# Reordering the constants' load, the writer groups, the weight folds and one softmax sum in a fused attention and routing kernel

## What was changed

The load of the large constants (identity, masks) is issued once the third piece of the projection weights has landed; the small columns that are wanted early go ahead, with two columns more (`eps`, `one`), and ScalarE's first activation waits for those alone. The six groups of last writers and the index steps run one tile later on VectorE, and the transposes and copies of the indices one tile later on TensorE and ScalarE; the load of the sources is issued after two more stores. The fold parts of weights 1 and 2 are cut in halves by `ks` and spread over more `attend` steps, and their copies come later. In a turn VectorE does the fifth pair's masks (steps 8 and 9) between the two softmax sums of the self-attention, and that pair's divisions after the second.

```diff
-            sp.dma_start(ar.tensor[:, CONST - 1 - SN:CONST], a["consts"][:, CONST - 1 - SN:CONST]).then_inc(s_lens, 16)
+            sp.dma_start(ar.tensor[:, CONST - 3 - SN:CONST], a["consts"][:, CONST - 3 - SN:CONST]).then_inc(s_lens, 16)
...
-            sp.dma_start(ar.tensor[:, 0:CONST - 1 - SN], a["consts"][:, 0:CONST - 1 - SN]).then_inc(s_consts, 16)
+            sp.wait_ge(s_wqkv[KD - 2], 16)
+            sp.dma_start(ar.tensor[:, 0:CONST - 3 - SN], a["consts"][:, 0:CONST - 3 - SN]).then_inc(s_consts, 16)
...
+            store_kv(9, 1)
+            store_q(7, 1)
             sp.wait_ge(s_src, 1)
...
-            store_kv(9, 1)
-            store_q(7, 1)
...  # tensor engine
+            project(14, 7, 0)
+            turn_queries(12, 0)
             pe.wait_ge(s_pre, PRE_IDX)
             (transposes of the indices)
-            two_tiles(6)
+            project(15, 7, 1)
+            turn_queries(13, 1)
...
-            def fold(n, banks, parts):
+            def fold(n, banks, parts, ks=range(KD)):
                 for m in parts:
-                    for k in range(KD):
+                    for k in ks:
...
+            fold(1, (2, 3, 0, 1), (3,), (0, 1))
             attend(0, 1)
-            fold(1, (2, 3, 0, 1), (3,))
+            fold(1, (2, 3, 0, 1), (3,), (2, 3))
             attend(0, 2)
             pe.wait_ge(folded_act, 2)
             fold(2, (2, 3, 0, 1), (0,))
             attend(0, 3)
-            fold(2, (2, 3, 0, 1), (1,))
+            fold(2, (2, 3, 0, 1), (1,), (0, 1))
             attend(0, 4)
+            fold(2, (2, 3, 0, 1), (1,), (2, 3))
             pe.wait_ge(folded_dve, 2)
-            fold(2, (2, 3, 0, 1), (2,))
+            fold(2, (2, 3, 0, 1), (2,), (0, 1))
             attend(0, 5)
-            fold(2, (2, 3, 0, 1), (3,))
+            fold(2, (2, 3, 0, 1), (2,), (2, 3))
             attend(0, 6)
+            fold(2, (2, 3, 0, 1), (3,), (0, 1))
             attend(0, 7)
+            fold(2, (2, 3, 0, 1), (3,), (2, 3))
             attend(0, 8)
...  # scalar engine: indices copied after norms(14), not before squares(14); copy_folded(2) after attend 7, not 5
-            act.wait_ge(s_consts, 32)
+            act.wait_ge(s_lens, 32)
             nc.scalar.activation(warm, eps, ACT.Sqrt)
...  # vector engine: t == 2, 2 + GROUPS, 10, 11, 12 become 3, 3 + GROUPS, 11, 12, 13; copy_folded(2) two pairs later
-                if 2 <= t < 2 + GROUPS:
-                    last_writers(t - 2)
+                if 3 <= t < 3 + GROUPS:
+                    last_writers(t - 3)
...
-                for j in range(PT):
-                    (sum and reciprocal of j)
-                if ahead >= 1:
-                    attend(d + 1, 4)
+                sum_self(d, 0)
+                if ahead >= 1:
+                    for s in (8, 9):
+                        mask_scores(d + 1, s)
+                sum_self(d, 1)
+                if ahead >= 1:
+                    for s in (8, 9):
+                        divide_probs(d + 1, s)
```

More of the change, by code:

```diff
@@ L612, in _ @@
             pe.transpose(bank[6][:, 4 * B:5 * B], idx_f[0:B, 2, 0:P], ident[0:B, 0:B]).then_inc(s_idx_t, 1)
-            two_tiles(6)
-            def fold(n, banks, parts):
+            project(15, 7, 1)
+            turn_queries(13, 1)
+            def fold(n, banks, parts, ks=range(KD)):
                 for m in parts:
-                    for k in range(KD):
+                    for k in ks:
                         mm = pe.matmul(bank[banks[m]][:], w_c_t[:, k, m * P:(m + 1) * P], (w_a_q, w_a_k, w_a_v)[n][:, k, :],
                                        start=(k == 0), stop=(k == KD - 1))
-                if parts[-1] == KD - 1:
+                if parts[-1] == KD - 1 and ks[-1] == KD - 1:
                     mm.then_inc(folded, 1)
@@ L1070, in _ @@
             two_tiles(6)
+            squares(14, 7, 0, False)
+            copy_queries(12, 6, 0)
+            norms(14, 7, 0)
             act.wait_ge(s_idx_t, 1)
@@ L1076, in _ @@
                 nc.scalar.copy(fresh_idx[r], bank[6][r, 4 * B:5 * B].rearrange("p (q b) -> p b q", b=2)[:, b]).then_inc(s_idx, 1)
-            two_tiles(7, False)
+            squares(15, 7, 1, False)
+            copy_queries(13, 6, 1)
+            norms(15, 7, 1)
             for u in range(2):
@@ L1202, in _ @@
             copy_folded(1, (2, 3))
-            for m in range(2, 6):
+            for m in range(2, 8):
                 attend(0, 0, m)
             copy_folded(2, (2, 3))
-            for m in range(6, 9):
-                attend(0, 0, m)
+            attend(0, 0, 8)
             copy_keys(1, 0, (2, 3), (0, 1, 2))
@@ L1422, in _ @@
                 invert(t, t % 2)
-                if t == 2:
+                if t == 3:
                     dve.wait_ge(s_win_in, 48)
-                if 2 <= t < 2 + GROUPS:
-                    last_writers(t - 2)
-                if t == 2 + GROUPS:
+                if 3 <= t < 3 + GROUPS:
+                    last_writers(t - 3)
+                if t == 3 + GROUPS:
                     join_writers()
-                if t == 10:
+                if t == 11:
                     index_blocks()
                     index_shift(3)
-                if t == 11:
+                if t == 12:
                     index_shift(2)
                     index_shift(1)
-                if t == 12:
+                if t == 13:
                     index_shift(0)
@@ L1485, in subtract_top, with sum_self @@
                 nc.vector.tensor_tensor(rows, rows, top_a[:, j].unsqueeze(2).to_broadcast([P, 2 * HP, T]), ALU.subtract).then_inc(sa_sub.sem, 1)
+            def sum_self(d, j):
+                dve.wait_ge(sa_exp.sem, sa_exp.at(d, j + 1))
+                nc.vector.tensor_reduce(sum_a[:, j], pa[:, j].rearrange("p h b t -> p (h b) t"), AX.X, ALU.add).then_inc(sa_sum.sem, 1)
+                dve.wait_ge(sa_sum.sem, sa_sum.at(d, j + 1))
+                nc.vector.reciprocal(rec_a[:, j], sum_a[:, j]).then_inc(sa_rec.sem, 1)
             def add_residual(d, j):
@@ L1580, in _ @@
             copy_folded(1)
-            for m in range(2, 6):
+            for m in range(2, 8):
                 attend(0, m)
             copy_folded(2)
-            attend(0, 6)
-            attend(0, 7)
             attend(1, 0)
```

## The program it belongs to

```python
# 1. x (32, 64, 512): attention over a paged key/value cache, window 256, 8 heads, 4 key heads, width 64
q, k, v = rms(x @ Wq.T), rms(x @ Wk.T), x @ Wv.T;  q, k = rope(q, pos), rope(k, pos)   # pos = kv_lens + t
k_blocks[blk, :, off] = k;  v_blocks[blk, :, off] = v           # block tables may name a block twice: last writer wins
a = softmax(mask(q @ k_all.T * SCALE)) @ v_all;  a = a @ Wo_c.T
# 2. causal self-attention over a, 16 heads of 32, and the residual
x = x + (softmax(causal((a @ Wq_a.T + bq) @ (a @ Wk_a.T + bk).T / sqrt(32))) @ (a @ Wv_a.T + bv)) @ Wo_a.T + bo
# 3. one of 16 experts (512 x 512) per sequence
h = x @ W[id] + b[id]
# 4. the 8 best tokens of each sequence by h @ w_router: attention, gated MLP, gated sum
h[idx] = gate * block(h[idx]) + (1 - gate) * h[idx]
out = x + h
```

## The kernel as it stood

| what | value |
|---|---|
| measured time, median of 3 | 980.65 us (980.32 to 981.8) |
| profiled execution: its time, its span | 977.1 us, 975.3 us |
| TensorE (PE) busy | 907.2 us (93%) |
| VectorE (DVE) busy | 559.2 us (57%) |
| ScalarE (ACT) busy | 393.5 us (40%) |
| GpSimd (POOL) busy | 307.5 us (32%) |
| granted TensorE clock, mean | 0.98 |
| PE in the chain that ended last | 72% |
| PE idle before line 656, for ACT line 1110 | 1.6 us |
| one fold part (8 matmul records of line 619) | 3.6 us |
| reciprocal behind the second sum (line 1544) | 0.26 us |

### Profiler output for the unedited kernel

One profiled execution on the slowest core, in us unless ns is written; L12 is line 12 of the kernel. 1 busy time (PEld: TensorE's weight loads), 2 busy tenths in 40 slices (PEclk: granted clock), 3 DMA queues, 4 the chain that ended last, 5 costly groups with the idle time before them and its releaser, 6 DMA issues.

```text
span 975.3 us, 16803 instructions
## 1 busy us (share of the span) xinstructions
PE 907.2 (93%) x5242; PEld 558.7 (57%) x5242; DVE 559.2 (57%) x1372; ACT 393.5 (40%) x1424; POOL 307.5 (32%) x325
## 2 busy tenths in 40 slices
PE   6799998979999999999999999999984998999996
PEld 2344444557666666676476576666651445748862
DVE  5597851426738648458458377385463674606950
ACT  2678873434534534544435345344221014702100
POOL 6400046274354543562563564540203000000000
PEclk9899999979999999999999999999997999999998
DMA  6655342037236246246256264360764542023320
GB/s 203 186 183 171 143 162 79 12 104 229 68 122 218 74 147 212 56 155 210 80 171 191 88 220 119 137 214 1 239 258 162 203 145 105 1 87 143 120 83 22
DMA packets 48548, 134.64 MB, mean 138 GB/s; under 512 B 16011, under 2 KB 16107, under 8 KB 41058
## 3 DMA queue, kind: packets, MB, share of 16 engines
q1 hardware_dynamic: 30848, 97.62, 29.0%
q0 software_dynamic: 12576, 23.64, 8.5%
q10 hardware_dynamic: 5042, 12.33, 3.7%
HBM read 128.75 MB, written 21.55 MB: 154 GB/s over the span
## 4 chain that ended last, share of the span: by engine, by line
PE 72%; DVE 7%; issue 3%; ACT 2%; DMA 1%; POOL 0%; DVEq 0%; ACTq 0%; POOLq 0%
PE bank L683 6%; PE bank L754 6%; PE bank L974 6%; PE bank L909 6%; PE bank L692 6%; PE bank L739 6%; PE bank L711 5%; PE bank L656 4%; PE bank L667 4%; PE bank L645 4%; PE bank L619 4%; PE bank L960 3%; PE bank L996 3%; PE bank L702 3%; DVE arena L1542 2%
## 5 line engine op out<-in xcount | busy, mean ns | idle before, releaser
L585 PE MATMUL bank<-arena 128*128 128x512 f32 x256 | 116.5, 607 | 14.4 <-DMA arena<-in_w_qkv 8.3
L1104 ACT ACTIVATE arena<-arena 128x320 f32<-128x320 f32 x128 | 71.1, 560 | 111.3 <-DVE arena L1454 110.6
L1717 POOL DMA_INDIRECT arena<-kv_new,arena x80 | 80.5, 1006 | 35.0 <-issue 22.7
L585 PEld LDWEIGHTS bank<-arena 128*128 128x128 f32 x256 | 48.4, 195 | 72.3 <-issue 62.8
L1454 DVE CUSTOM_DVE_ANT_0 arena<-bank,arena 128x320 f32<-128x320 f32 x128 | 58.3, 489 | 45.9 <-PE bank L645 28.8
L1717 POOL DMA_INDIRECT arena<-in_cache,arena x64 | 65.8, 1028 | 29.5 <-issue 16.0
L1110 ACT COPY arena<-bank 128x384 f32<-128x384 f32 x128 | 60.0, 482 | 35.3 <-PE bank L667 35.0
L1823 POOL DMA_INDIRECT out<-arena x2 | 2.0, 1011 | 215.8 <-DVE arena L1708 215.8
L1774 POOL TENSOR_TENSOR arena<-arena 128x512 f32<-128x512 f32 x16 | 25.4, 1585 | 127.5 <-DVE arena L1513 127.5
L1756 POOL TENSOR_SCALAR arena<-arena 128x320 f32<-128x320 f32 x32 | 45.1, 1409 | 64.5 <-DVE arena L1454 61.0
L1464 DVE TENSOR_SCALAR arena<-arena 128x320 f32<-128x320 f32 x128 | 62.0, 485 | 4.5
(11 more groups left out here) (191 smaller groups left out, 1660.5 us busy)
## 6 DMA issues: line engine op xcount, KB each, us to landing
arena<-in_w_exp SPq DMA_DIRECT2D x32, 1024.0 KB, 8.6
xh_rows<-arena SPq DMA_DIRECT2D x16, 512.0 KB, 2.7
arena<-in_f_qkv SPq DMA_DIRECT2D x8, 1024.0 KB, 9.6
arena<-in_w_main ACTq DMA_DIRECT2D x10, 512.0 KB
arena<-in_x_t ACTq DMA_DIRECT2D x16, 256.0 KB, 2.8
kv_new<-arena SPq DMA_DIRECT2D x16, 256.0 KB, 2.1
q_turned<-arena SPq DMA_DIRECT2D x16, 256.0 KB, 2.3
arena<-q_turned SPq DMA_DIRECT2D x16, 256.0 KB, 3.5
```

The lines of the kernel that those rows point to most:

```text
L585: mm = pe.matmul(bank[2 * u + part][:], x_in[:, u, k, :], w_qkv[:, k, 512 * part:512 * part + 512], start=(k == 0), stop=(k == KD - 1))
L1104: nc.scalar.activation(cols, cols, ACT.Exp, bias=neg_c[:, s % 4:s % 4 + 1], scale=-1.0, accum_out=sum_c[:, s % 4:s % 4 + 1]).then_inc(expe ...
L1717: return pool.indirect_dma_start(out=dst, out_offset=None, in_=table, in_offset=bass.IndirectOffsetOnAxis(ap=idx, axis=0), bounds_check=to ...
```

## Forecast, written ahead of the run

The prediction took TensorE to set the time, busy for 907.2 of 975.3 us. Its terms: 980.65 - 7.3 - 3.5 - 0.4 + 0.6 = 970.05, said as 970.0 us, with a range of 967.0 to 974.5.

## On the chip

Faster: a run takes 1.2% less time than it did.

The changed kernel takes 969.22 us (968.31 to 971.11, 4 runs), the kernel before 981.22 us beside it: a ratio of 0.9881, with a 95% interval of 0.9863 to 0.9898, so 12.0 us less. The profiled execution of after took 969.18 us, with a span of 967.4 us. That of before took 977.1 us, 4.1 us under its own median of 981.22, so the two traces differ by only 7.9 us of span; the last part on why the prediction held says where such a difference can sit.

What follows compares the result with a forecast made beforehand.

Steps and rivals of the forecast that it cites:

- The masks of the fifth pair: In the seven steady turns: masks ahead of the second softmax sum end TensorE's 7.5 us wait for VectorE; 7.3 us gained.
- The fold pieces: In turn 0: half folds fill TensorE's waits of 1.87 and 1.6 us, gathered rows still awaited; 3.5 us gained.
- The start and the gathers: Before the turns: large constants off the projection weights' way gain 0.4 us; index copies and cached gathers 7.7 us later lose 0.6.

## Looking back

### Why the prediction held, and where its terms were off

The forecast was 970.0 us, within 967.0 to 974.5, with 0.94 for faster by over 0.2%. Measured were 969.22 us and a ratio of 0.9881 (0.9863 to 0.9898).

**The main cause** is that TensorE, which sets the time, lost waits in two places: seven waits for VectorE's masks (7.5 us) and the waits in turn 0 that fold pieces now fill (1.87 us once, 1.6 us in two pieces). With the fold pieces alone the kernel took 975.94 us for 981.44, 5.1 us less by its ratio of 0.9948 (0.9931 to 0.9964). With the new order of the sums alone it took 977.24 us, 4.2 us less by 0.9957 (0.9940 to 0.9974). The constants alone gave a ratio of 1.0001 (0.9986 to 1.0015), the writer groups alone (last writers and index steps one tile later) 0.9996 (0.9983 to 1.0008). The four add up to 9.6 us (5.1 + 4.2 + 0.4 - 0.1), the whole to 12.0; each has an interval of some 1.2 to 1.7 us either way. So the 2.4 us between may be scatter. That two parts help each other isn't excluded, since no kernel with two of them was run.

**The masks of the fifth pair: right mechanism, mis-sized term.** The forecast was that the masks end 1.4 us earlier, more than TensorE's wait of 7.5 us over seven turns, that the divisions move little, and that 7.3 us is gained. The wait vanished whole. In the sixth turn, the same to 0.03 us in all traces of one order, TensorE's next scores started 1.33 us earlier. But the turn fell only from 67.41 to 66.40 us, since 0.33 us was given back at the weighing of the self-attention's values: VectorE's divisions ended only 0.65 us earlier. There TensorE waits for VectorE's divisions and for its copies of the transposed probabilities, which stand in VectorE's list behind the second sum. Two more kernels with the new order, in which only the second sum moves further back, show that it is these. With the sum behind the divisions the weighing started 39.87 us into the turn for 39.46, and with the sum behind the copies too at 39.13. (The latter turn still took 67.20 us, as TensorE met the late sum in two later waits; the two kernels took 978.04 and 976.62 us for 981.00.) The seven turns went from 474.60 to 469.36 us in the traces, 5.2 us, and the part alone measured 4.2 us (2.6 to 5.9). What the term left out is the next thing that VectorE owes: nearly the whole wait was taken for the gain.

**The fold pieces: right waits, the clock left out.** The forecast was 3.5 us: the waits of 1.87 and 1.6 us filled, and the rows gathered for turn 1 still last, since their gathers start only 3.7 us earlier. The traces bear out each: both waits are gone, the wait for the gathered rows stayed at 2.5 us, and the turning of those keys starts 4.3 us earlier, 0.7 of it from the stage ahead. The part alone gave 5.1 us (3.5 to 6.8), so the time by itself doesn't exclude the forecast of 3.5. The traces show that TensorE's clock adds to it. With the old order TensorE worked 3.37 of 6.00 us around the start of the attention, and in five of six traces its granted clock fell behind that from 2.4 to 1.2 GHz for a while (0.80 on average over the next 12 us in one). What took 4.37 us without the fall then took 5.58 to 7.10 us. With the new order it worked 5.24 of 6.00 us there, in the kernel with the fold pieces alone, and the clock stayed at 1.00 in both traces. The trace that the prediction was made from is the one in which the clock had not fallen, so it couldn't be read there. From the first scores of turn 0 to the key columns of turn 1 the kernel with the fold pieces alone took 115.61 us, for 119.79 in that trace and 121.24 and 121.40 in two whose clock had fallen.

The clock falls again a little later, behind the wait of 2.5 us for the gathered rows, and there in all eight traces: twelve products take 1.55 us for 0.88, and the 32 of the next key columns 8.65 to 10.18 us, where they take 7.1 to 7.2 in later turns. That wait is left by the change, and so is this cost. The page "TensorE: Matmul & The Clock Gate" of the Trainium skill (section "What's actually happening") describes a gate with these two levels, set by how busy the engine has been in windows that run on regardless of the kernel. By that rule the same idle time can cost one execution and not another; the traces agree, with 0 to 2.7 us for the same code at the first fall.

**The start and the gathers: next to nothing, as forecast, but not by the terms.** The forecast was 0.4 us gained by the constants' load and 0.6 us lost by gathers that start 7.7 us later. The cached gathers started 6.6 us later (135.61 us for 129.03), the fresh ones 1.3 us later, and TensorE turned the first keys without a wait for them, so nothing was lost. The large constants did get out of the way of the projection weights: the wait for their later pieces, 0.33 to 0.90 us in five of the six traces with the constants loaded as before, is in neither of the two others, and TensorE waits for ScalarE instead, whose third tile hangs on the window blocks. The page "DMA: Bandwidth & Descriptors" of the Trainium skill (section "Issuing engines are not separate DMA queues") says that loads issued by different engines interleave on the same 16 engines; the vanished wait agrees. The whole change started the third pair of projections at 44.28 us for 45.31, but with the constants alone it started at 45.74 and with the writer groups alone at 46.28. The seven other traces start it at 45.31 to 46.28 us, so they differ among themselves by nearly as much. Over all eight the first weights landed at 7.20 to 8.12 us and the small tables at 8.73 to 9.84, both earliest in the trace of the whole change. So the 1.0 us isn't put down to a part; whether chance or the two parts together gave it stays open.

**Why the total came out right.** One term was 2 to 3 us too large (7.3 for 5.2 in the traces and 4.2 measured alone) and another about 1.6 us too small (3.5 for 5.1 measured alone), and they partly cancel. That the total lies within 1 us of the measured time is in part luck.

**Why the two traces show less than the times.** The profiled execution of before took 977.1 us for a median of 981.22. It escaped the clock's first fall in turn 0: to the key columns of turn 1 it took 119.79 us, where two traces with the same order of folds and sums took 121.24 and 121.40. Its last turn took 64.49 us, where six traces with the same code there took 65.08 to 65.48; behind the same wait of 2.63 us the clock fell in those six (64 products in 3.16 to 3.63 us) and not in it (2.08 us). The spans of the kernels with only the constants and only the writer groups moved were 979.6 and 980.2 us, for 975.3, though their median times were no different from before.

### What to carry to other kernels

When a wait of the bounding engine is taken away, follow what the releasing engine does next: the gain is the wait less what the next product in its list is now late by, and in the sixth turn of this kernel a quarter of it (0.33 of 1.33 us) went that way. Idle time of TensorE in a stretch of mixed small work costs more than its length where it lets the clock fall, so the granted clock behind a wait is to be looked at in several executions before the wait is priced. A wait that is left, here the one for the gathered rows, keeps that cost. A single trace may be the lucky one; compare its own time with the median before durations are taken from it.

### What the runs showed of the hardware that was not expected

- Two waits of 0.46 and 1.87 us, one soon after the other, came ahead of a fall of the granted clock in five of six traces: the same six transposes took 1.51 us for 1.00, and the same fold part 4.34 to 5.85 us for 3.60. Behind a single wait of 2.63 us in the last turn it fell in six traces of seven, and behind the wait of 2.5 to 2.7 us for gathered rows in all eight, whether two breaks of 0.8 us stood ahead of it or none.
- The same loads land with a scatter that hides what the change of their order did: the first weights at 7.20 to 8.12 us, the small tables at 8.73 to 9.84 us.
- VectorE's second sum, moved twice by a few microseconds in its own list, took the sixth turn from 66.40 to 66.82 and 67.20 us with no change of the work.
